# Fused attention and FP4 feed-forward block: reordered VectorE steps, an unrolled ScalarE loop, loads on one queue, and four neighbouring tokens on each partition

### What does this kernel compute?

```python
# x: (4, 2048, 256) f32; 16 heads of 16; w_gate, w_up: (704, 256); w_down: (256, 704)
def reference(x, Wq, Wk, Wv, Wo, w_gate, w_up, w_down):
    xn = layernorm(x)                                # no gain, no bias, eps 1e-5
    return x + attention(xn, Wq, Wk, Wv, Wo) + ffn(xn, w_gate, w_up, w_down)

def attention(x, Wq, Wk, Wv, Wo):                    # causal, rotary positions on q and k
    q, k, v = (heads(x @ W.T) for W in (Wq, Wk, Wv))
    q, k = rope(q), rope(k)
    s = where(causal, einsum('bhqd,bhkd->bhqk', q, k) / sqrt(16), lowest)
    return merge(softmax(s) @ v) @ Wo.T

def fp4(x):                                          # blocks of 16 along the last dimension
    scale = max(max(abs(block)) / 6, 1e-12)
    return nearest_of([0, .5, 1, 1.5, 2, 3, 4, 6])(abs(block / scale)) * sign(block) * scale

def ffn(x, w_gate, w_up, w_down):                    # every operand quantised by fp4
    h = silu(fp4(x) @ fp4(w_gate).T) * (fp4(x) @ fp4(w_up).T)
    return fp4(h) @ fp4(w_down).T
```

### What does the change do?

- x is read and y is written so that partition p of a group holds tokens 4p to 4p+3, one piece of 4 KB, in place of four pieces of 1 KB that lie 128 tokens apart. The turned inputs for q, k and v are put back in token order by a write at a stride of four elements. In the last stage the scaling reads its two operands at a stride of four and writes them by tile.
- VectorE's order in a group of the first stage is changed. The third tile's rounding comes before the subtraction of `second_rest` and holds the first add of a down product; the third add is inside the scaling of the next input's second half.
- ScalarE takes the first q/k product before the magnitude of the next input's first half.
- ScalarE's attention loop is written out.
- ScalarE's queue issues all loads of attention outputs in the last stage.

```diff
-def fp4_scaled(nc, link, src, amax, nscale, inv, scaled):
+def fp4_scaled(nc, link, src, amax, nscale, inv, scaled, between=None):
...
     link(nc.vector.tensor_reduce(amax, blocks, AX.X, ALU.max, apply_absolute_value=True))
+    if between is not None:
+        between()
     link(nc.vector.tensor_scalar(nscale, amax, -1.0 / 6.0, -1e-12, ALU.mult, ALU.min))
...
-def fp4_rounded(nc, link, scaled, magic, nscale, out):
+def fp4_rounded(nc, link, scaled, magic, nscale, out, between=None):
...
     link(nc.vector.scalar_tensor_tensor(out=scaled, in0=magic, scalar=1.25 * MAGIC, in1=scaled,
                                         op0=ALU.max, op1=ALU.subtract))
+    if between is not None:
+        between()
...
@@ norm_ffn_qkv, sync
-            xr = d["x"].rearrange("(t p) k -> p t k", p=P)
+            xr = d["x"].rearrange("(g p t) k -> g p t k", p=P, t=GT)
-            sp.dma_start(x_all[:, 0:GT, :], xr[:, 0:GT, :]).then_inc(x_first, 16)
+            sp.dma_start(x_all[:, 0:GT, :], xr[0]).then_inc(x_first, 16)
...
@@ norm_ffn_qkv, scalar, take
                     src = bank.rearrange("p (k c) -> p k c", c=HALF * P)
+                    if kind == "x":
+                        dst = xT[:, 0:KT, :].rearrange("p k (c u) -> p k u c", u=GT)[:, :, t * HALF:(t + 1) * HALF, :]
+                        src = bank.rearrange("p (k u c) -> p k u c", k=KT, u=HALF)
...
@@ norm_ffn_qkv, scalar, group
                 taken("x", 1, ahead=1)
+                taken("qk", 0, ahead=1)
                 magnitude_x(0)
-                taken("qk", 0, 1, ahead=1)
+                taken("qk", 1, ahead=1)
...
@@ norm_ffn_qkv, vector, group
                 round_h(g, more, 1)
+                round_h(g, more, 2, lambda: add_down(g, more, 0))
+                scale_h(g, 3)
                 second_rest(g)
-                add_down(g, more, 0)
-                round_h(g, more, 2)
-                scale_h(g, 3)
+                add_down(g, more, 1)
                 if more:
                     scale_x(g + 1, ahead, 0)
-                add_down(g, more, 1)
                 round_h(g, more, 3)
                 if more:
                     round_x(ahead, 0, g)
-                    scale_x(g + 1, ahead + 1, 1)
-                add_down(g, more, 2)
+                    scale_x(g + 1, ahead + 1, 1, lambda: add_down(g, more, 2))
+                else:
+                    add_down(g, more, 2)
                 third_part(g)
...
@@ attention, scalar
-            with loop(nc, act, ITERS) as it:
+            for it in range(ITERS):
                 iteration(it)
...
@@ out_projection, sync
-            rows = out.rearrange("(g t p) k -> g p t k", t=GT, p=P)
-            def second_half(g):
-                load_turned(sp, d, attT[g], g, 1, att_loaded[g - FIRST])
-
+            rows = out.rearrange("(g p t) k -> g p t k", t=GT, p=P)
             load_sums(sp, d, sums[:], BATCH - 1, sums_loaded)
-            for g in range(FIRST, FIRST + AHEAD):
-                second_half(g)
...
             for g in range(GROUPS):
-                if FIRST + AHEAD + g < GROUPS:
-                    second_half(FIRST + AHEAD + g)
...
@@ out_projection, scalar
             for g in range(FIRST, GROUPS):
-                load_turned(act, d, attT[g], g, 0, att_loaded[g - FIRST])
+                for k in range(KT):
+                    load_turned(act, d, attT[g], g, k, att_loaded[g - FIRST])
...
@@ out_projection, vector, scale
-                    nc.vector.tensor_tensor(scaledT[g % 2][:, k, :], attT[g][:, k, :], spread[:, g % 2, k, :],
+                    by_tile = [a.rearrange("p (c t) -> p t c", t=GT) for a in (attT[g][:, k, :], spread[:, g % 2, k, :])]
+                    nc.vector.tensor_tensor(scaledT[g % 2][:, k, :].rearrange("p (t c) -> p t c", t=GT), *by_tile,
                                             ALU.mult).then_inc(scaled_ready, 1)
```

More of the change, by code:

```diff
@@ L304, in _ @@
             for g in range(1, GROUPS):
-                sp.dma_start(x_all[:, g * GT:(g + 1) * GT, :], xr[:, g * GT:(g + 1) * GT, :]).then_inc(x_loaded, 16)
+                sp.dma_start(x_all[:, g * GT:(g + 1) * GT, :], xr[g]).then_inc(x_loaded, 16)
             sp.dma_start(woT[:], d["woT"].rearrange("(t p) n -> p t n", p=P)).then_inc(wo_loaded, 16)
@@ L609, in reciprocals, with scaled_to @@
                                                op1=ALU.mult).then_inc(ln_ready, 1)
-            def scaled_to(n, par, src):
+            def scaled_to(n, par, src, between=None):
                 w = src.shape[1]
@@ L616, in scaled_to, with rounded_to @@
                 fp4_scaled(nc, link, src, amax[:, 0:b], nscale[:, par, 0:b], inv[:, 0:b],
-                           scaled[:, par, 0:w]).then_inc(scaled_ready, 1)
-            def rounded_to(n, par, out):
+                           scaled[:, par, 0:w], between).then_inc(scaled_ready, 1)
+            def rounded_to(n, par, out, between=None):
                 w = out.shape[1]
@@ L623, in rounded_to, with scale_x @@
                 return fp4_rounded(nc, link, scaled[:, par, 0:w], magic[:, par, 0:w],
-                                   nscale[:, par, 0:w // FP4_BLOCK], out)
+                                   nscale[:, par, 0:w // FP4_BLOCK], out, between)
             def halves_of(a, half):
                 return a[:, half * HALF:(half + 1) * HALF, :].rearrange("p t k -> p (t k)")
-            def scale_x(g, n, half):
+            def scale_x(g, n, half, between=None):
                 dve.wait_ge(xn_ready, g * GT + HALF * (half + 1))
-                scaled_to(n, half, halves_of(xn, half))
+                scaled_to(n, half, halves_of(xn, half), between)
             def round_x(n, half, before=None):
@@ L680, in scale_h, with round_h @@
                 scaled_to(n, t % 2, hid[:])
-            def round_h(g, more, t):
+            def round_h(g, more, t, between=None):
                 if t >= 2:
                     wait_full(dve, g, more, ("h1", t - 2, 0))
-                rounded_to(g * QUANTISED + HALVES + t, t % 2, hq[:, t % 2, 0:INNER]).then_inc(hq_ready, 1)
+                rounded_to(g * QUANTISED + HALVES + t, t % 2, hq[:, t % 2, 0:INNER], between).then_inc(hq_ready, 1)
             def add_down(g, more, t):
@@ L1317, in out_projection @@
     Y_SLOTS = 4
-    AHEAD = 3
     with ExitStack() as ctx:
```

### What does the profiler show before the change?

How to read it: one execution, slowest core, us unless ns; L and a number is a source line. 1 busy time by engine, 2 the same in 40 slices (tenths; PEclk the granted TensorE clock), 3 DMA queues, 4 the chain that set the end, 5 groups by cost and what they waited for, 6 DMA issues and landing times. The chain is left out here.

```text
span 2617.7 us, 53519 instructions
## 1 busy us (share of the span) xinstructions
PE 2458.6 (94%) x14338; PEld 1179.0 (45%) x14338; DVE 2245.0 (86%) x4839; ACT 1606.5 (61%) x3261; POOL 86.3 (3%) x271
## 2 busy tenths in 40 slices
PE   4799999999998799999999999999999999999987
PEld 2455555555555244344344343344344344443335
DVE  8899898898887898898898888888888988988824
ACT  2445445544443177777777777777777777776730
POOL 0000000000000100000000000000000000000010
PEclk8899999999999599999999999999999999999998
DMA  5111111211121512112112112112112122110034
GB/s 187 57 56 69 68 59 64 69 69 57 67 69 57 136 39 66 40 54 72 30 60 66 40 54 72 34 60 72 34 60 68 32 66 59 41 54 6 26 113 172
DMA packets 141386, 168.36 MB, mean 64 GB/s; under 512 B 14048, under 2 KB 107536, under 8 KB 141200
## 3 DMA queue, kind: packets, MB, share of 16 engines
q1 hardware_dynamic: 139216, 162.11, 19.7%
q10 hardware_dynamic: 1984, 3.79, 0.4%
HBM read 97.17 MB, written 67.90 MB: 63 GB/s over the span
## 5 line engine op out<-in xcount | busy, mean ns | idle before, releaser
L1188 ACT ACTIVATE prob<-score 128x512 f32<-128x512 f32 (+3 forms) x2560 | 1153.3, 545 | 436.1 <-PE score L1124 236.1
L1263 DVE TENSOR_REDUCE top<-tile 128x1 f32<-128x512 f32 x1536 | 957.6, 681 | 103.4 <-PE tile L1094 95.9
L1119 PE MATMUL score<-qs,ks 99*128 99x512 bf16 (+3 forms) x2560 | 813.8, 350 | 22.8 <-ACT prob L1188 16.6
L1094 PE MATMUL tile<-ks,qs 96*128 96x512 bf16 (+3 forms) x2560 | 776.2, 355 | 22.6 <-DMA ks<-qkp 14.0
L1139 PE MATMUL acc<-prob,vs 128*32 128x512 f32 (+3 forms) x5120 | 535.5, 536 | 0.0
L1268 DVE CUSTOM_DVE_ANT_0 tile<-tile,mask 128x128 f32<-128x128 f32 (+3 forms) x1024 | 470.0, 519 | 75.2 <-PE tile L1094 73.1
L1119 PEld LDWEIGHTS score<-qs,ks 99*128 99x128 bf16 x2560 | 244.6, 97 | 437.5 <-ACT prob L1188 248.6
L1094 PEld LDWEIGHTS tile<-ks,qs 96*128 96x128 bf16 x2560 | 238.7, 98 | 290.9 <-DVE top L1263 81.9
L335 PE MATMUL gu<-wguT,xT 128*128 128x512 f32 (+1 forms) x768 | 314.7, 563 | 15.6 <-DVE hid L678 15.6
L1139 PEld LDWEIGHTS acc<-prob,vs 128*32 128x32 f32 x5120 | 133.5, 109 | 244.3 <-issue 134.1
L335 PEld LDWEIGHTS gu<-wguT,xT 128*128 128x128 f32 x768 | 144.9, 192 | 163.2 <-issue 125.2
(11 more groups left out here) (114 smaller groups left out, 1627.0 us busy)
## 6 DMA issues: line engine op xcount, KB each, us to landing
qkp<-parts SPq DMA_DIRECT2D x192, 128.0 KB
vscr<-vt SPq DMA_DIRECT2D x16, 1024.0 KB, 4.5
vs<-vscr SPq DMA_DIRECT2D x16, 1024.0 KB, 5.8
oscr<-acc_sb SPq DMA_DIRECT2D x64, 256.0 KB, 2.1
qs<-qkp SPq DMA_DIRECT2D x64, 192.0 KB, 3.4
ks<-qkp SPq DMA_DIRECT2D x64, 192.0 KB, 3.4
x_all<-in_x SPq DMA_DIRECT2D x16, 512.0 KB, 8.9
qs<-qkp SPq DMA_DIRECT2D x64, 128.0 KB, 3.1
```

The source lines that it names most:

```text
L1094: mm = nc.tensor.matmul(bank[:, h * width:(h + 1) * width], qs[par][0:ROWS, h0 + h, q0:q0 + P], ks[par][0:ROWS, h0 + h, k0:k0 + width], st ...
L1119: mm = nc.tensor.matmul(bank[:, 0:width], ks[par][0:ROWS_M, h, kb * P:(kb + 1) * P], qs[par][0:ROWS_M, h, qb * GROUP + off:(qb + 1) * GROU ...
L1188: nc.scalar.activation(prob[:, k % PROB_SLOTS, 0:width], score[:, k % SCORE_SLOTS, 0:width], ACT.Exp, scale=HEAD ** -0.5).then_inc(probs_r ...
L1263: nc.vector.tensor_reduce(top[:, j, h0, c:c + 1], bank, AX.X, ALU.max).then_inc(tile_taken, 1)
```

### How long did it take before?

| what | value |
|---|---|
| time, median of 3 | 2618.02 us |
| profiled execution: its own time, its span | 2619.84 us, 2617.7 us |
| mean granted TensorE clock | 0.969 of full |
| PE, DVE, ACT busy in the span | 94%, 86%, 61% |
| first stage (start and 16 groups) | 0 to about 860 us |
| one full group of it, start to start of the same matmuls (310.28 to 359.67) | 49.4 us |
| attention | about 907 to 2521 us |
| last stage | 2523.8 to 2617.7 us |
| one undisturbed group of it, start to start of its matmuls (2532.84 to 2537.02) | 4.2 us |
| busy in 260 to 400 us (140 us): PE, DVE, ACT | 132.06, 123.24, 69.10 us |
| busy in 2550 to 2618 us (68 us): PE, DVE, DMA share | 49.94, 31.74 us, 0.49 |

### Did it help?

The kernel now needs 1.8% less time.

The changed kernel takes 2572.05 us (median of four runs, 2571.71 to 2573.94) against 2618.73 us for the kernel before, measured beside it: a ratio of 0.9823, with a 95% interval of 0.9806 to 0.984, or 46.7 us less. The profiled execution has a span of 2569.9 us, 47.8 us less than before.

The account below looks back on a forecast made before the run. TensorE was taken to set the first stage's pace, with waits for exponentials in attention and for stores of y in the last stage. Gains of 27 + 13 + 13 = 53 us gave 2565 us, range 2545 to 2592 us.

Parts of the forecast that it names:

- The three gains forecast: First stage 27 us, attention 13 us and last stage 13 us less, in sum 53 us.
- First stage, the stop: TensorE's 1.72 us stop at the third tile's hidden values: 1.8 us less in each of 15 full groups, 27 us.
- under 4 us of slack: First stage: VectorE has under 4 us of slack in a group and will take back part of what shifts.
- the step that failed: First stage: turned inputs written at a stride of four by copies that keep their element count, put at nothing.
- Attention: ScalarE reloads its table every loop turn, 1.28 us; TensorE's exponential waits sum to 14.2 us; writing the loop out gains 13 us.
- slower case: About 2630 us if strided operands double copies and scaling, 20 us, and ScalarE's sixteenfold instructions, fetched late, eat the rest; slower: 0.03.
- Last stage: 94 us stage: 4 KB pieces and a queue free of loads let stores of y keep up, 13 us less.
- about 72 us: Last stage: ScalarE's queue issues 40 loads at 1.8 us each, so the last group's come after about 72 us.
- the 19 us that full pace would bring: Last stage: with groups every 4.2 us throughout, it would end 19 us sooner.
- The way to slower: Strided operands double the copies of x and the reciprocals' scaling, 32 of 0.64 us, 20 us; part of the 2630 us case.

### Why was the prediction right in sum, and where its steps missed?

The forecast was 2565 us with a range of 2545 to 2592 us; 2572.05 us was measured. The three gains forecast, 27, 13 and 13 us (53 us), came out as 22.9, 16.9 and 8.0 us (47.8 us in the profiled executions): the first and the last were put too high, the second too low. The main cause of the gain is the new order of VectorE's steps in the first stage: with the old order put back, together with one job of ScalarE, the kernel took 2604.78 us, 32.7 us more. Next is the written-out loop (2589.22 us with the loop back, 17.2 us more), then the single queue for loads (2581.04 us with two queues, 9.0 us more). The layout, four neighbouring tokens on each partition, gives none of it: with it undone the kernel took 2568.68 us. The four differences sum to more than the measured 46.7 us in part because order and layout are not independent: the new layout makes the first stage 11.5 us longer in the old order and 6.1 us longer in the new one.

**First stage, the stop.** The prediction said that TensorE stops for 1.72 us in each group because the third tile's rounding on VectorE stands behind a 2.28 us subtraction, and that 1.8 us of waits would go from each of 15 groups, 27 us. The stop is gone, and the new order with the old layout makes the first stage 29.0 us shorter (831.9 against 860.9 us). That this is so near to 27 us is partly luck. A group in which the clock never fell went from 48.3 to 47.1 us in that kernel, 1.2 us and not 1.8 us; most of the rest came from the clock, which the prediction did not name. It took 49.4 us for the length of every group. Only seven of 14 were that long; the other seven took 48.3 us. Behind the same stop, the mean granted clock over 6 us was 0.72 in one group and 1.00 in the next. 10.0 of the 21.1 us that 14 groups gained with the whole change are such stretches at 1.2 GHz, and 11.1 us are shorter waits. In three kernels with a stop of 1.5 to 1.7 us (the kernel before, the old order put back, the first add moved ahead of the rounding) seven of 14 groups are of the long kind. With a stop of 2.11 us the clock fell in all 14. In the four kernels with the new order whole it fell in none. Why it fell behind only half of the shorter stops is open. The prediction also gave VectorE under 4 us of slack in a group; its idle time before was 16.76 us in 140 us, 5.9 us for a group of 49.4 us.

**First stage, the step that failed.** The prediction put the strided writes of the turned inputs "at nothing", as their element count stays. The copy went from 0.59 to 1.08 us, TensorE waits 0.54 us for one in each group, and with the old layout the first score tile comes at 831.9 instead of 838.0 us: 6.1 us lost. In the old order the first stage is 11.5 us longer with the new layout (872.4 against 860.9 us). The Trainium skill (SBUF — State Buffer, in the section on the DMA port swizzle) says that this memory has lines of 16 bytes and that an access to a new line pays; every float written at a stride of four is on a new line, and the copy's measured 0.5 us more agrees with that. The same note of the Trainium skill lists four floats as a stride that is still free. The runs differ: the copy at exactly that stride takes 1.8 times as long, and the measurement decides.

**First stage, the new order is one piece.** The prediction named the move of the rounding ahead of the subtraction, and the placing of the third add inside the scaling. It did not see that the first add, inside the rounding, is needed as well. With that add ahead of the rounding and the subtraction left behind it, VectorE waits 1.92 us for the down product, TensorE still stops for 1.52 us, and the kernel took 2603.94 us. So the subtraction alone is not the cause of the stop. With the subtraction ahead and the adds left inside, the bank is freed late, TensorE stops 2.11 us one tile earlier, and the kernel took 2631.12 us.

**Attention.** The prediction said that the loop loads ScalarE's table in every turn, that TensorE waits for it, and that 13 of 14.2 us of waits would go. The loads of the exponentials' table went from 16 to 1, and attention became 16.9 us shorter; with the loop alone put back the kernel took 17.2 us more. The mechanism was right and the term under-sized: TensorE's waits for the exponentials went from 14.2 to 0.8 us, as forecast, and some 4 us more went that no such wait shows. All of it is within the removed loads' own time (15 x 1.28 = 19.2 us). The Trainium skill (ScalarE: Activation LUTs, What ACT_TABLE_LOAD costs) gives about 1283 ns for one such load, and the trace shows a mean of 1283 ns. The prediction's slower case feared that the sixteenfold instruction stream of the written-out loop would be fetched too late; it showed no harm: of TensorE's waits for the exponentials 0.8 us are left.

**Last stage.** The prediction said that stores of y stood behind loads in SyncE's queue, and that one queue with 40 loads would then set the pace. Both are shown: with the loads shared again the stage is back at 93.0 us, with 22.2 us of waits for stores; and in the changed kernel the last five groups wait 15.9 us for loads. The term was over-sized: 8.0 us came, not 13 us. The prediction let the last group's loads come after about 72 us, the time that the queue needs to issue them. They were issued within 64.2 us, sooner than that, but the last group's scaling could start only 76.1 us into the stage (2560.03 against 2483.92 us): loads arrive some time after their issue. So the limit by loads takes back 11 of the 19 us that full pace would bring. The new layout has no part in the gain: with the old one and one queue the stage takes the same 86.0 us, and with the new one and two queues 93.0 us against 93.9 us before. The scaling of the reciprocals went from 0.68 to 1.07 us with its strides; it is hidden behind TensorE until the loads set the pace.

**The way to slower.** The prediction gave about 2630 us if strided operands doubled the copies of x and the scaling, 32 of 0.64 us or 20 us. There are 32 of each and not 32 in all. Together they grew by 28 us (32 x 0.49 and 32 x 0.39 us), but the first stage became 6.1 us longer by them, and the last stage takes the same time with either layout, since most of it is off the path.

**Not tried.** ScalarE's move of the first q/k product was undone only together with VectorE's order. It does not carry the gain by itself: with it kept and only VectorE's first add moved, the kernel took 2603.94 us. Whether issue on one queue or the landing of the loads sets the 1.6 us for each load of the last stage was not taken apart.

### What carries over to other kernels?

Before taking a wait row times the number of turns, compare the turns: if their lengths fall into two kinds, the granted clock of the stretch behind the stop shows what the stop costs beyond its own length. Larger pieces of a transfer are worth a strided operand only where something waits for that transfer; read the wait for the store or load first, and then ask which queue it stands in. When steps on a busy engine are reordered, follow every bank and buffer that each step frees: half of a good order can be worse than the old one.

### What did the runs show of the hardware?

- Stops of TensorE of 1.5 to 1.7 us, in a stage in which it is busy 93 to 94% of the time, were followed by some microseconds at 1.2 GHz in seven of 14 groups, in three kernels alike, at 1.1 to 1.7 us (once 2.6 us) a time; stops of 2.11 us were followed by them in all 14. With no stop longer than 0.55 us in these groups the clock never fell.
- On ScalarE a copy of 128x512 floats took 0.59 us with contiguous writes and 1.08 us at a stride of four floats. On VectorE a product of 128x512 floats took 0.68 us with contiguous reads and 1.07 us with both reads at that stride.
- Stores of 512 KB landed 8.0 us after issue as 1 KB pieces and 6.0 us as 4 KB pieces (medians), in a queue without loads. The loads of x at the start took longer from issue to landing in 4 KB pieces (14.5 against 8.9 us, medians) but were issued closer together, the last at 17.9 against 28.1 us, so that the last landed 3.7 us earlier. Only the first of them was waited for.
